# Expert weights in six gathered regions instead of three, in an attention and mixture-of-experts layer

**Trace summary.** How to read it: one execution, slowest core, us unless ns; L and a number is a source line. 1 busy time by engine, 2 the same in 40 slices (tenths; PEclk the granted TensorE clock), 3 DMA queues, 4 the chain that set the end, 5 groups by cost and what they waited for, 6 DMA issues and landing times.

```text
span 3074.1 us, 41616 instructions; the slowest of 8 cores (3040.3 to 3074.1 us)
## 1 busy us (share of the span) xinstructions
PE 2813.1 (92%) x15485; PEld 1514.4 (49%) x15485; DVE 1111.3 (36%) x1545; ACT 793.0 (26%) x1246; POOL 563.1 (18%) x482
## 2 busy tenths in 40 slices
PE   5999886888989877499999999999999999899998
PEld 2444444666666643244454554445444545344444
DVE  5565555455555547211121211111111212122408
ACT  3443334344444443111111111111111111111110
POOL 0000000000000006422222222222222222133223
PEclk9999997999999999699999999999999999899999
DMA  8999996477777754576213223421432121233407
GB/s 243 276 295 267 267 285 201 157 243 246 241 240 240 228 182 139 186 310 250 69 56 123 89 62 119 169 68 56 179 109 69 55 69 55 111 114 105 137 28 260
DMA packets 168325, 507.13 MB, mean 165 GB/s; under 512 B 42304, under 2 KB 42432, under 8 KB 163520
## 3 DMA queue, kind: packets, MB, share of 16 engines
q1 hardware_dynamic: 98464, 299.40, 30.5%
q0 software_dynamic: 54720, 150.60, 14.6%
q10 hardware_dynamic: 14944, 54.47, 5.4%
HBM read 750.19 MB, written 175.64 MB: 301 GB/s over the span
## 4 chain that ended last, share of the span: by engine, by line
PE 64%; DMA 17%; DVE 8%; issue 5%; ACT 4%; SPq 0%; DVEq 0%; POOL 0%; ACTq 0%; POOLq 0%
DMA wr_scr<-XS 10%; PE pb L322 7%; PE pb L324 6%; PE pb L323 6%; PE pb L621 4%; PE pb L628 4%; PE pb L624 4%; PE pb L625 4%; PE pb L622 4%; PE pb L623 4%; PE pb L656 4%; PE pb L658 4%; PE pb L661 4%; DMA R<-wr_scr,XC 3%; PE pb L598 2%
## 5 line engine op out<-in xcount | busy, mean ns | idle before, releaser
L322 PE MATMUL pb<-XW,R 128*128 128x256 bf16 (+1 forms) x1152 | 336.2, 292 | 73.3 <-ACT XW L1236 30.0
L323 PE MATMUL pb<-XW,R 128*128 128x256 bf16 (+1 forms) x1152 | 336.5, 292 | 0.0
L324 PE MATMUL pb<-XW,R 128*128 128x256 bf16 (+1 forms) x1152 | 336.2, 292 | 0.0
L1036 DVE TENSOR_TENSOR XW<-pb,XW 128x512 f32<-128x512 f32 x79 | 54.6, 691 | 778.8 <-ACT XW L1344 778.8
L697 DVE TENSOR_TENSOR XS<-XS 128x1024 bf16<-128x1024 f32 x182 | 237.7, 1313 | 231.0 <-ACT XS L1126 231.0
L1413 POOL DMA_INDIRECT R<-wr_scr,XC x158 | 156.3, 989 | 611.7 <-PE pb L628 598.1
L1126 ACT CAST XS<-XS 128x1024 bf16<-128x1024 f32 x192 | 198.5, 1044 | 225.3 <-DMA wr_scr<-XS 200.4
L621 PE MATMUL pb<-R,XW 128*128 128x512 bf16 x632 | 240.1, 380 | 9.7 <-DMA R<-wr_scr,XC 7.6
L1344 ACT ACTIVATE XW<-pb 128x512 f32<-128x512 f32 x79 | 47.2, 598 | 774.3 <-PE pb L625 774.3
L656 PE MATMUL pb<-XS,XW 128*128 128x512 bf16 x632 | 240.7, 381 | 4.5 <-DMA XS<-wr_scr,XC 4.2
L658 PE MATMUL pb<-XS,XW 128*128 128x512 bf16 x632 | 240.7, 381 | 0.0
(11 more groups left out here) (184 smaller groups left out, 4489.0 us busy)
## 6 DMA issues: line engine op xcount, KB each, us to landing
XS<-w SPq DMA_DIRECT2D x192, 512.0 KB, 6.1
wr_scr<-XS SPq DMA_DIRECT2D x192, 512.0 KB, 8.2
y_scr<-XW SPq DMA_DIRECT2D x79, 512.0 KB, 2.7
XS<-ws SPq DMA_DIRECT2D x24, 512.0 KB, 4.2
XW<-x ACTq DMA_DIRECT2D x16, 512.0 KB, 11.6
xT_scr<-XW ACTq DMA_DIRECT2D x16, 512.0 KB, 10.0
XW<-xT_scr ACTq DMA_DIRECT2D x8, 1024.0 KB, 10.4
R<-x ACTq DMA_DIRECT2D x16, 512.0 KB, 5.3
```

The lines of the kernel that those rows point to most:

```text
L322: pe.matmul(out, sh, mh, start=first, stop=False)
L323: pe.matmul(out, sh, ml, start=False, stop=False)
L324: return pe.matmul(out, sl, mh, start=False, stop=last)
```

**Starting point.**

- time, median of 3 runs: 3072.13 us (3063.63 to 3079.89)
- time of the profiled execution: 3075.61 us
- its span on the slowest core, and on all: 3074.1 us; 3040.3 to 3074.1 us
- TensorE busy with products: 2813.1 us (92%)
- GpSimd busy: 563.1 us (18%)
- gathers and other software DMA: 150.60 MB, 14.6% of 16 DMA engines
- chain that ended last: TensorE 64%, DMA 17%, VectorE 8%

**Reference program.**

```python
x = _layernorm(x + attn(x, Wq, bq, Wk, bk, Wv, bv, Wg, bg, Wo, bo))
# mixture of experts; c holds the routing weights, zero for experts not chosen
h1 = jnp.einsum('td,edi->tei', xt, w1)        # w1, w3: (16, 1024, 512)
h3 = jnp.einsum('td,edi->tei', xt, w3)
a = jax.nn.silu(h1) * h3
y = jnp.einsum('tei,eid,te->td', a, w2, c)    # w2: (16, 512, 1024)
z = jax.nn.silu(xt @ ws1) * (xt @ ws3) @ ws2
x = _layernorm(x + y + z)
```

**Modification.** The three regions become six of half the size, each with its own scratch table (rows of 8 KB instead of 16 KB), its own load semaphore and its own signal from TensorE. Each is gathered for the next tile when its own two chunks of products are done. A tile then has six weight gathers instead of three, of the same bytes in sum. The order of TensorE's products is the same.

```diff
--- before.py
+++ after.py
@@ -88,8 +88,8 @@
 
     "ve_rt", "ve_exp", "se_rt", "ve_sel", "ve_hot", "pe_pp", "pe_src", "ve_widx", "ve_src",
 
-    "ld_ga", "ld_gb", "ld_gc", "ld_hr0", "ld_hr1", "pe_tx", "se_thi", "ve_tlo",
-    "pe_wa", "pe_m1", "pe_m3", "se_ms", "ve_ma", "pe_ta", "se_ahi", "ve_alo",
+    "ld_g0", "ld_g1", "ld_g2", "ld_g3", "ld_g4", "ld_g5", "ld_hr0", "ld_hr1", "pe_tx", "se_thi", "ve_tlo",
+    "pe_w0", "pe_w1", "pe_w2", "pe_w4", "pe_m1", "pe_m3", "se_ms", "ve_ma", "pe_ta", "se_ahi", "ve_alo",
     "pe_y0", "pe_y1", "se_yc", "ve_yc", "st_y0", "st_y1",
 
     "ld_htm0", "ld_htm1", "ld_htm2", "ld_htm3", "pe_s1", "pe_s3", "se_ss", "se_s3", "gp_sa",
@@ -119,8 +119,8 @@
     xT_scr = nc.dram_tensor("xT_scr", [NT, 128, 2048], BF16, kind="Internal").ap()
     hT_scr = nc.dram_tensor("hT_scr", [NT, 128, 2048], BF16, kind="Internal").ap()
 
-    wr_scr = [nc.dram_tensor("wr%d_scr" % r, [NE * 128, 8192], BF16, kind="Internal").ap()
-              for r in range(3)]
+    wr_scr = [nc.dram_tensor("wr%d_scr" % r, [NE * 128, 4096], BF16, kind="Internal").ap()
+              for r in range(6)]
     y_scr = nc.dram_tensor("y_scr", [NST * 128, D], F32, kind="Internal").ap()
 
     with ExitStack() as ctx:
@@ -188,7 +188,7 @@
 
         def stage_store(n):
             m = STAGE[n][1]
-            e, r, j = m // 12, m % 12 // 4, m % 4
+            e, r, j = m // 12, m % 12 // 2, m % 2
             return wr_scr[r][e * 128:(e + 1) * 128, j * 2048:(j + 1) * 2048], wout[m % 3]
 
         def stage_split(n):
@@ -241,7 +241,8 @@
                                               for i in range(7)]
 
 
-        rgA, rgB, rgC = bf(R0[:, 0:4096]), bf(R0[:, 4096:8192]), bf(XS[:, 0:4096])
+        rg = [bf(R0[:, r * 2048:(r + 1) * 2048]) for r in range(4)]
+        rg += [bf(XS[:, 0:2048]), bf(XS[:, 2048:4096])]
         hrow = [XS[:, 4096:5120], XS[:, 5120:6144]]
         ybuf = [XW[:, 6400:7424], XW[:, 7424:8448]]
         hTt = [bf(XW[:, 8448:9472]), bf(XW[:, 9472:10496])]
@@ -608,12 +609,9 @@
                     pe.wait_ge(sem["se_ss"], 8)
                     pe.wait_ge(sem["se_s3"], 8)
                 for c in range(8):
-                    if c == 0:
-                        pe.wait_ge(sem["ld_ga"], 16 * (t + 1))
-                    elif c == 4:
-                        pe.wait_ge(sem["ld_gb"], 16 * (t + 1))
-                    rg = v3((rgA, rgB)[c // 4], 4)
-                    w1c, w3c = rg[:, (c % 4) // 2 * 2, :], rg[:, (c % 4) // 2 * 2 + 1, :]
+                    if c % 2 == 0:
+                        pe.wait_ge(sem["ld_g%d" % (c // 2)], 16 * (t + 1))
+                    w1c, w3c = rg[c // 2][:, 0:2048], rg[c // 2][:, 2048:4096]
                     hi_at = slice(c % 2 * 512, c % 2 * 512 + 512)
                     lo_at = slice(1024 + c % 2 * 512, 1536 + c % 2 * 512)
                     sh, sl = hi[:, c * 128:(c + 1) * 128], lo[:, c * 128:(c + 1) * 128]
@@ -626,8 +624,8 @@
                     if c == 7:
                         m1.then_inc(sem["pe_m1"], 1)
                     m3 = pe.matmul(b3, sl, w3c[:, hi_at], start=False, stop=(c == 7))
-                    if c == 3:
-                        m3.then_inc(sem["pe_wa"], 1)
+                    if c in (1, 3, 5):
+                        m3.then_inc(sem["pe_w%d" % (c // 2)], 1)
                     elif c == 7:
                         m3.then_inc(sem["pe_m3"], 1)
 
@@ -644,13 +642,13 @@
 
             def tile_y(t):
                 pe.wait_ge(sem["ve_alo"], t + 1)
-                pe.wait_ge(sem["ld_gc"], 16 * (t + 1))
                 if t:
                     pe.wait_ge(sem["se_yc"], t)
                     pe.wait_ge(sem["ve_yc"], t)
-                rg = v3(rgC, 4)
                 for j in range(4):
-                    wj = rg[:, j, :]
+                    if j % 2 == 0:
+                        pe.wait_ge(sem["ld_g%d" % (4 + j // 2)], 16 * (t + 1))
+                    wj = rg[4 + j // 2][:, j % 2 * 2048:j % 2 * 2048 + 2048]
                     sh, sl = aTm_hi[:, j * 128:(j + 1) * 128], aTm_lo[:, j * 128:(j + 1) * 128]
                     for hf in range(2):
                         pe.matmul(pb[2 + hf][:, :], sh, wj[:, hf * 512:hf * 512 + 512],
@@ -660,6 +658,8 @@
                     for hf in range(2):
                         mm = pe.matmul(pb[2 + hf][:, :], sl, wj[:, hf * 512:hf * 512 + 512],
                                        start=False, stop=(j == 3))
+                        if j == 1 and hf == 1:
+                            mm.then_inc(sem["pe_w4"], 1)
                         if j == 3:
                             mm.then_inc(sem["pe_y%d" % hf], 1)
 
@@ -1420,17 +1420,18 @@
                     sem["ld_hr%d" % (t % 2)], 16)
 
             def load_w(r, t):
-                rows((rgA, rgB, rgC)[r], wr_scr[r][:, :], widx[:, t:t + 1], row_max).then_inc(
-                    sem[("ld_ga", "ld_gb", "ld_gc")[r]], 16)
+                rows(rg[r], wr_scr[r][:, :], widx[:, t:t + 1], row_max).then_inc(
+                    sem["ld_g%d" % r], 16)
 
             for i in range(3):
                 gp.wait_ge(sem["st_p%d" % i], 16 * (NPRE // 3))
             gp.wait_ge(sem["ve_widx"], 1)
             gp.wait_ge(sem["pe_src"], 1)
-            load_w(0, 0)
-            load_w(1, 0)
+            for r in range(4):
+                load_w(r, 0)
             gp.wait_ge(sem["gp_wlo"], NSTAGE - NVE)
-            load_w(2, 0)
+            for r in range(4, 6):
+                load_w(r, 0)
             gp.wait_ge(sem["ve_src"], 1)
             for i in range(2):
                 gp.wait_ge(sem["st_h%d" % i], 128)
@@ -1441,13 +1442,16 @@
                     gp.wait_ge(sem["pe_tx"], 2 * (t + 1))
                     load_h(t + 2)
                 if t + 1 < NST:
-                    gp.wait_ge(sem["pe_wa"], t + 1)
-                    load_w(0, t + 1)
+                    for r in range(3):
+                        gp.wait_ge(sem["pe_w%d" % r], t + 1)
+                        load_w(r, t + 1)
                     gp.wait_ge(sem["pe_m3"], t + 1)
-                    load_w(1, t + 1)
+                    load_w(3, t + 1)
                 if t:
+                    gp.wait_ge(sem["pe_w4"], t)
+                    load_w(4, t)
                     gp.wait_ge(sem["pe_y1"], t)
-                    load_w(2, t)
+                    load_w(5, t)
 
 
             def load_y(i):
```

**Effect.** Change in run time: -0.58%.

The kernel became faster: ratio of the times after to before 0.9942, 95% interval 0.9922 to 0.9961. On the 3072.13 us of before that is -17.8 us (-12 to -24 us), to about 3054 us; the plain median of 21 executions after was 3058.29 us.

A forecast was written before the change was run, and what follows sets the result against it. The prediction took TensorE to set the pace in the stage of 79 expert tiles. It summed -9 us for waits, +2 us for token rows and 0 for staging stores to -7 us, from 3072 to 3065 us, range 3050 to 3082.

The forecast's parts named there:

- The forecast of 9 us from the waits: Expert tiles: an earlier gather gives back most of TensorE's 11.8 us of waits for expert weights, counted as -9 us.
- The 2 us feared for three more gathers: Ahead of the first token rows: three more gather issues delay their request up to 3.8 us, counted as +2 us.
- The zero for the stores that stage the weights in DRAM: Staging stores, about 307 us of the chain: rows of 8 KB instead of 16 KB counted 0, a few us doubt.
- the way to a slower kernel: Staging stores: halved rows slow them by 5%, +15 us, ending at 3080 us; slower by over 0.5% had chance 0.10.
- no change over 0.5% as the likeliest case: Whole kernel: time within 0.5% of before, chance 0.73, against 0.17 for faster and 0.10 for slower.

**Why the prediction was right in direction and too small.**

**The main cause.** The kernel became faster by 0.58% (interval 0.39 to 0.78%) because TensorE hardly waits for the next expert's weights any more, and no longer runs slowly after the longest of these waits. The stretch from the first to the last product of the expert tiles fell from 1351.9 to 1337.7 us in the mean of the cores, -14.2 us; the waits for weights within it fell from 13.2 to 1.7 us. With six tables and six gathers but the old times of gathering and of waiting, the stretch was 1354.1 us, with 14.9 us of waits. With the early gather alone it was 1343.7 us, with 6.8 us of waits; with the waiting by halves alone (TensorE starts on a half as soon as that half is there, and the gathers go out as late as before) 1344.1 us, with 7.5 us. So the gain comes from the two together, and the new table layout carries none of it. They are not two equal shares. In the second tile, and in all tiles later than 200 us after the first gather but the last, either alone took away nearly all waits (from 4.7 to 0.6 and 0.5 us), while the last tile's wait of 3.8 us stayed at 3.5 or 3.6 us with either alone and went only with both. There the first half of `w2` has to be asked for earlier, and the second half, asked for when the tile before ends, has to be needed later.

**The forecast of 9 us from the waits was right in kind, too small, and named half of the mechanism.** It took the waits of one core, 11.8 us, and left some of them standing. That core had less than the mean of the cores (13.2 us), and after the change it had none; the mean fell by 11.5 us. The forecast gave it all to the earlier gather, which alone left 6.8 us of waits. It also placed the 11 shorter waits of that core ahead of a tile's first product; in the trace seven of them stand in the middle of the tile, ahead of the second region.

**The step that was mis-sized: a wait was priced at its own length.** The forecast called the 11.8 us of waits all that could be given back. The last tile shows what was left out. Its output product follows directly on that of the tile before it, so the gather of `w2`, asked for when the latter ends, had no time to hide in. The timeline of TensorE on core 7 before (start us, us, engine, line, operation; in brackets the idle time and what ended it):

```profile
2630.28 0.59 PE L656 MATMUL pb<-XS,XW 128*128 128x512 bf16 x1 [3.75 <-DMA XS<-wr_scr,XC]
2630.66 0.63 PE L658 MATMUL pb<-XS,XW 128*128 128x512 bf16 x1
2631.08 0.63 PE L656 MATMUL pb<-XS,XW 128*128 128x512 bf16 x1
...
2635.35 0.63 PE L656 MATMUL pb<-XS,XW 128*128 128x512 bf16 x1
2635.78 0.55 PE L658 MATMUL pb<-XS,XW 128*128 128x512 bf16 x1
...
2637.89 0.59 PE L661 MATMUL pb<-XS,XW 128*128 128x512 bf16 x2
```

The same tile on core 7 after:

```profile
2591.84 0.38 PE L654 MATMUL pb<-XS,XW 128*128 128x512 bf16 x1 [1.94 <-DVE XW L1043]
...
2592.70 0.59 PE L659 MATMUL pb<-XS,XW 128*128 128x512 bf16 x2
...
2596.59 0.59 PE L659 MATMUL pb<-XS,XW 128*128 128x512 bf16 x2
```

And the windows of these stretches, before and then after (length, busy us of TensorE, its weight loads, VectorE, ScalarE and GpSimd, each with its number of instructions; then TensorE's granted clock, the busy share of the DMA engines, and GB/s):

```profile
2626.00:2630.20 4.20, 0.53 (x5) 0.29 (x3) 1.38 (x2) 1.17 (x2) 0.99 (x1) 0.89 0.33 125
2630.20:2634.00 3.80, 3.72 (x9) 1.35 (x10) 0.00 (x0) 0.00 (x0) 0.00 (x0) 0.50 0.00 0
```

```profile
2589.90:2591.80 1.90, 0.00 (x1) 0.00 (x0) 1.13 (x2) 0.67 (x2) 0.99 (x1) 1.00 0.32 129
2591.80:2597.20 5.40, 5.34 (x24) 2.28 (x24) 0.00 (x0) 0.09 (x1) 0.00 (x0) 1.00 0.15 52
```

Before, TensorE was idle for 3.75 us, and the products behind that ran at a granted clock of 0.50, the lower of its two levels (1.2 of 2.4 GHz): 0.63 us each instead of 0.38, started 0.43 us apart. The Trainium skill, "TensorE: Matmul & The Clock Gate", section "What's actually happening", says that an idle array falls to 1.2 GHz and is released by activity; the 0.50 here agrees. After the change the idle time is 1.94 us, for VectorE, and the clock stays at 1.00. From the start of the wait to the end of the last product it was 11.95 us before (2626.53 to 2638.48) and 7.28 us after (2589.90 to 2597.18). Of these 4.7 us, 1.8 are the shorter wait and 2.9 the clock. All eight cores had a wait of 3.7 to 4.4 us at this place before and none for weights after; the 4.7 us of core 7 are about a third of the 14.2.

Counted over the expert tiles of all cores, products of 0.6 us or more were, in the mean of a core, 9.9 in the first tile, 8.9 in the last and 5.3 between them before, and 7.6, 0 and 0.9 after. That is 15.5 fewer, at 0.21 us each (0.43 less 0.22 us from start to start) about 3.3 us. The first tile's part of this, 0.5 us, is behind the token rows and not due to the weights. So the 14.2 us are 11.5 us of weight waits and 3.3 us of clock, less 2.4 us of VectorE waits that came into view (1.9 us at the last tile, 0.5 at the start of early tiles). This makes 12.4 us. Of the other 1.8 us, 1.2 are in how a wait is counted: the profile lets it begin at the end of the product ahead, 0.38 us after that one's start, while without a wait the next product starts after 0.22 us. Each of the 7.5 waits fewer is thus worth 0.16 us more than its listed length. The last 0.6 us stays open.

**What waits are left lie where experts follow each other quickly.** From the end of the second tile to 200 us after the first gather the waits fell from 4.6 to 1.6 us in the mean of the cores; after the change only 0.1 us stood elsewhere. Windows of core 5, three of 16 us in this part before, and two after (columns as above):

```profile
1296.00:1312.00 16.00, 13.37 (x68) 6.55 (x66) 3.27 (x5) 2.84 (x5) 3.95 (x4) 1.00 0.99 310
1312.00:1328.00 16.00, 12.49 (x60) 5.72 (x59) 1.38 (x2) 1.17 (x2) 2.96 (x3) 1.00 0.99 347
1328.00:1344.00 16.00, 12.74 (x65) 6.31 (x64) 3.27 (x5) 2.84 (x5) 2.96 (x3) 1.00 1.00 348
```

```profile
1293.00:1309.00 16.00, 16.00 (x82) 8.05 (x81) 2.83 (x5) 2.31 (x5) 6.25 (x7) 1.00 1.00 337
1309.00:1325.00 16.00, 14.28 (x70) 6.53 (x69) 2.79 (x5) 2.20 (x4) 5.93 (x6) 1.00 1.00 341
```

A full set of weights is 6.3 MB (three regions of 128 rows of 16 KB), and a tile of products takes about 17 us: 370 GB/s are needed where the expert changes at every tile. The DMA engines were busy throughout and moved 310 to 348 GB/s; that TensorE waited for this reason is inferred from these figures. The Trainium skill, "HBM Reference", section "Specifications (TRN2)", gives an effective 358 GB/s for each core; these stretches lie 3 to 13% under it, though core 5 moved 388 GB/s from 1332 to 1349 us, so the figure is no ceiling here. I read the gain there as transfers moved ahead into time in which the DMA engines had room; no run measured that by itself. After the change three cores still wait 2.8 to 7.0 us and five not at all. On core 2, which has the 7.0 us, these windows after the change hold most of it, and the DMA engines are busy throughout there too:

```profile
1312.00:1328.00 16.00, 13.66 (x66) 6.33 (x66) 3.27 (x5) 2.31 (x5) 5.93 (x6) 1.00 1.02 358
1328.00:1344.00 16.00, 12.65 (x61) 5.92 (x62) 3.27 (x5) 2.84 (x5) 4.94 (x5) 1.00 0.97 309
```

**The 2 us feared for three more gathers to be issued ahead of the first token rows were too much.** The request went out 3.8 us later on core 7, but the rows landed 22.97 us after the first gather instead of 23.41. The forecast had read this time as a limit of the transfer, not of the issue, and that agrees: from 1262 to 1282 us before, the DMA engines were 0.96 to 0.99 busy with the 6.3 MB of weights and the rows. Over the cores the time from the first gather to the first expert product grew from 28.4 to 29.0 us; in the three kernels with parts of the change undone it was 28.5 to 29.7.

**The zero for the stores that stage the weights in DRAM was right**, and with it the way to a slower kernel fell, stores slowed by the halved rows: with the 8 KB rows and the old timing the ratio was 1.0016 (0.9986 to 1.0047), and in the mean of the cores the first gather, which follows these stores, came within 5 us of where it came before in every kernel. The 4 us by which it came earlier in the profile after lie within this scatter: the cores of one execution before differ by 34 us there (1224.5 to 1258.3).

**The sum.** Forecast were -9 us for the waits and +2 us for the token rows, -7 us, and no change over 0.5% as the likeliest case. Read from the traces it is -14.2 + 0.6 = -13.6 us, within the -12 to -24 us of the ratio's interval; the mean spans of the cores differ by 12.5 us. The forecast lay as near as it did partly by luck: it left out the low clock behind the waits (3.3 us) and also the VectorE waits behind them (2.4 us), and these work against each other. What the trace does not explain of the -17.8 us in its middle is within that interval and stays open.

**What to carry to other kernels.**

When a buffer cannot be doubled, halve it: a refill that starts after half of the use, and a consumer that waits for half of the load, each lengthen the time that the transfer may take. Here either alone was enough for most single waits, and the longest one, where the load is asked for directly ahead of its use, went only with both. Price a wait of TensorE with the products behind it, not with its length alone, wherever it is long enough that the granted clock falls: look at the clock in the window after the wait. Before counting on an earlier load, look whether the DMA engines are already busy throughout: 1.6 of the 1.7 us of waits that stayed here were in such a stretch.

**What the runs showed that was not expected.**

A gather that moves nothing is not free where it is waited for directly. At the last tile before the change, the window of 4.2 us around the gather moved 125 GB/s x 4.2 us = 525 KB, which is the 512 KB store of a result that runs there; the gather itself moved no weights that can be seen, and TensorE still waited 3.75 us for it to be issued and to report. Nor did a wait's length alone settle when the lower clock came: behind the wait of 3.7 to 4.4 us at the last tile the first product already took 0.58 or 0.59 us on five cores, 0.50 on one and still 0.38 on two, and those two had 7 slow products (0.6 us or more) each in that tile, the others 5 to 12.

Right behind the last expert tile stands a wait nearly as long as all waits for weights together (13.2 us), and the change leaves it: TensorE waits 12.3 us before and 12.7 us after (means of the cores) for token features whose load is asked for only when the last product is done, on core 7 before at 2639.86 us, after the product's end at 2638.48. So the time saved at the last tile does reach the end.
